# Attention with rank-one scores: bounds by halves, two exponentials after the copies, f16 row scores, another weave

## What was changed

Row scores come from two f16 halves of `sj`, made by two VectorE operations, against an f16 identity; the bounds (`less`, `less_top`) are made after two tiles each; ScalarE runs the exponentials of tiles 0 and 1 ahead of the leaky function of tiles 2 and 3, and those of tiles 2 and 3 in `tail`, each behind the copy of a turned tile; the reciprocal of the sums comes a step later; and all of `ORDER` is redrawn. `SMALL` counts the small operations of a use.

```diff
@@ -43,7 +43,7 @@
 MASKED = -1e30
 SCALE = float(DK) ** -0.5
 SLOPE = 0.2
-SMALL = 3
+SMALL = 5
 STREAMS = 2
 
 
@@ -106,11 +106,11 @@
 
 
 
-ORDER = ("22220220202220222002222002222022020022022202000222201011011010110101110101101100",
-         "01010001010001000001010111011100111011101111101110010010001011100100010111101100",
-         "11011011010000000100000000101010111011100111011100111110111001000001111001000011",
-         "11101100111010110000100000000100001100101110111011101111111101011001000001000010",
-         "0001010001101011011111001111111111011101000110100001010101010100101011111111")
+ORDER = ("20222220202202022220220200222020022202222202000222210001111010111011011101101001",
+         "01000001010001000001010111011100111111011111011010010010000111101001011001111011",
+         "00110100011001000000000000011010110111001111110111111100010100100010111011000001",
+         "11101100110110100101000100000000000110101110110111101111111110100110100100000101",
+         "0000000000110110111110110111111111100100001010000101100111101010101011111111")
 
 
 def build(nc, x, adj, Wq, Wk, Wv, Wo, attn_w, attn_b, W1, b1, W2, b2, g1, beta1, g2, beta2,
@@ -146,6 +146,9 @@
         mask_self_pair = sb("mask_self", [P, STREAMS, NT, NT, P], BF16)
         mask_self = [mask_self_pair[:, s, :, :, :] for s in range(STREAMS)]
         ident_bf = sb("ident_bf", [P, P], BF16)
+        ident_half = sb("ident_half", [P, P], F16)
+        sj_hi = sb("sj_hi", [P, STREAMS, NT], F16)
+        sj_lo = sb("sj_lo", [P, STREAMS, NT], F16)
         Y = sb("y", [P, NT, D], F32)
         hT_hi = [sb(f"hT_hi{s}", [P, ND, N], F16) for s in range(2)]
         hT_lo = [sb(f"hT_lo{s}", [P, ND, N], F16) for s in range(2)]
@@ -686,6 +690,7 @@
                                             base=0, pattern=[[-1, P]], channel_multiplier=1).then_inc(ident_ready, 1)
                     pool.wait_ge(ident_ready, 5)
                     nc.gpsimd.tensor_copy(ident_bf[:, :], ident[:, :]).then_inc(ident_ready, 1)
+                    nc.gpsimd.tensor_copy(ident_half[:, :], ident[:, :]).then_inc(ident_ready, 1)
                     norm(0, 0)
                     for s in range(STREAMS):
 
@@ -974,11 +979,12 @@
 
                 def row_scores(s, use):
 
-                    pe.wait_ge(dot_done[s], dots_of(use) if use else NT)
+                    pe.wait_ge(halves_done[s], 2 * use + 2)
                     free.wait("P0")
                     for t in range(NT):
-                        last = nc.tensor.matmul(PB[0][:, t * P:t * P + P], sml[:, s, 1, t:t + 1].to_broadcast([P, P]),
-                                                ident[:, :], start=True, stop=True)
+                        for half in (sj_hi, sj_lo):
+                            last = nc.tensor.matmul(PB[0][:, t * P:t * P + P], half[:, s, t:t + 1].to_broadcast([P, P]),
+                                                    ident_half[:, :], start=half is sj_hi, stop=half is sj_lo)
                     last.then_inc(sj_ready[s], 1)
                     free.by("P0", (z_ready[s], NT * (use + 1)))
 
@@ -1289,19 +1295,30 @@
                     if use < USE_L2:
                         yield from idle(2)
                     act.wait_ge(small_done[s], SMALL * n + 1)
-                    for t in range(NT):
-                        act.wait_ge(z_ready[s], NT * use + t + 1)
-                        nc.scalar.activation(PR[:, s, t, :], ZS[s][:, t, :], ACT.Prelu, bias=sml[:, s, 2, t:t + 1],
-                                             alpha=SLOPE).then_inc(leaky_ready[s], 1)
-                        if t % 2:
-                            yield
-                    yield
-                    act.wait_ge(small_done[s], SMALL * n + SMALL)
-                    for t in range(NT):
-                        act.wait_ge(leaky_ready[s], NT * n + t + 1)
-                        nc.scalar.activation(PR[:, s, t, :], PR[:, s, t, :], ACT.Exp, bias=less_top[:, s, t:t + 1],
-                                             accum_out=RSUM[:, s, 0, t:t + 1]).then_inc(p_ready[s], 1)
-                    yield
+                    leaky(s, use, 0)
+                    leaky(s, use, 1)
+                    yield
+                    exponential(s, use, 0)
+                    exponential(s, use, 1)
+                    leaky(s, use, 2)
+                    leaky(s, use, 3)
+                    yield
+                    yield
+                    yield
+
+                def leaky(s, use, t):
+
+                    act.wait_ge(z_ready[s], NT * use + t + 1)
+                    nc.scalar.activation(PR[:, s, t, :], ZS[s][:, t, :], ACT.Prelu, bias=sml[:, s, 2, t:t + 1],
+                                         alpha=SLOPE).then_inc(leaky_ready[s], 1)
+
+                def exponential(s, use, t):
+
+                    n = use if use < USE_L2 else 3
+                    act.wait_ge(small_done[s], SMALL * n + (3 if t < 2 else 5))
+                    act.wait_ge(leaky_ready[s], NT * n + t + 1)
+                    nc.scalar.activation(PR[:, s, t, :], PR[:, s, t, :], ACT.Exp, bias=less_top[:, s, t:t + 1],
+                                         accum_out=RSUM[:, s, 0, t:t + 1]).then_inc(p_ready[s], 1)
 
                 def tail(s, use):
                     for i in range(len(tail_steps)):
@@ -1311,6 +1328,8 @@
                             free.wait(f"PTH{t}")
                             nc.scalar.activation(PTH[:, t, :], PB[t % 2][:, :], ACT.Copy).then_inc(pt_hi[s], 1)
                             free.by(f"PTH{t}", (agg_ps[s], NT * use + t + 1))
+                        if t < 2 and not odd and use != USE_L2:
+                            exponential(s, use, t + 2)
                         if use >= USE_L2 and t >= 3 and odd:
                             exp_below(s, use - USE_L2, t - 3)
                         yield
@@ -1508,6 +1527,13 @@
                                                in1=a_bc[:, use, a, :], scale=1.0, scalar=0.0, op0=ALU.mult,
                                                op1=ALU.add, accum_out=dst[:, t:t + 1]).then_inc(dot_done[s], 1)
 
+                def halves(s, use):
+
+                    v.tensor_copy(sj_hi[:, s, :], sml[:, s, 1, :]).then_inc(halves_done[s], 1)
+                    dve.wait_ge(halves_done[s], 2 * use + 1)
+                    v.tensor_tensor(sj_lo[:, s, :], sml[:, s, 1, :], sj_hi[:, s, :], ALU.subtract)\
+                        .then_inc(halves_done[s], 1)
+
                 def last_norm(s, l):
 
                     for t in range(NT):
@@ -1543,6 +1569,8 @@
                     if use == 0:
                         dve.wait_ge(xn_ready[s], 1)
                         dots(s, use, sj, 1)
+                        dve.wait_ge(dot_done[s], NT)
+                        halves(s, use)
                         yield
                         dots(s, use, si, 0)
                         dve.wait_ge(dot_done[s], DOTS)
@@ -1566,14 +1594,17 @@
                                                in1=m[s][:, t, :, :].rearrange("p j q -> p (j q)"), scale=1.0,
                                                scalar=-3e38, op0=ALU.add, op1=ALU.max,
                                                accum_out=top[:, t:t + 1]).then_inc(z_ready[s], 1)
+                        if t % 2:
+                            h = slice(t - 1, t + 1)
+                            dve.wait_ge(z_ready[s], NT * use + t + 1)
+                            dve.wait_ge(small_done[s], k + t)
+                            v.scalar_tensor_tensor(less[:, h], top[:, h], -1.0, c[:, h], ALU.mult, ALU.subtract)\
+                                .then_inc(small_done[s], 1)
+                            dve.wait_ge(small_done[s], k + t + 1)
+                            v.scalar_tensor_tensor(less_top[:, s, h], less[:, h], SLOPE, less[:, h], ALU.mult, ALU.min)\
+                                .then_inc(small_done[s], 1)
                         if t == 1:
                             yield
-                    dve.wait_ge(z_ready[s], NT * (use + 1))
-                    dve.wait_ge(small_done[s], k + 1)
-                    v.scalar_tensor_tensor(less, top, -1.0, c, ALU.mult, ALU.subtract).then_inc(small_done[s], 1)
-                    dve.wait_ge(small_done[s], k + 2)
-                    v.scalar_tensor_tensor(less_top[:, s, :], less, SLOPE, less, ALU.mult, ALU.min)\
-                        .then_inc(small_done[s], 1)
                     if use == USE_L3:
                         lower_x(s, L1N + 2)
                     yield from idle(3)
@@ -1589,7 +1620,7 @@
                             dve.wait_ge(pt_hi[s], NT * use + i + 1)
                             v.tensor_tensor(PTL[:, i, :], PB[i % 2][:, :], PTH[:, i, :], ALU.subtract)\
                                 .then_inc(pt_lo[s], 1)
-                        if i == 1:
+                        if i == 2:
                             dve.wait_ge(p_ready[s], NT * (use + 1))
                             v.reciprocal(RINV[:, s, 0, :], RSUM[:, s, 0, :]).then_inc(rinv_ready[s], 1)
```

(4 more changed lines are left out.)

## The computation

```python
def _L1_gnn_ref(...):
    for l in range(attn_w.shape[0]):
        si = x @ attn_w[l, :d]
        sj = x @ attn_w[l, d:]
        scores = si[:, :, None] + sj[:, None, :] + attn_b[l]
        scores = jnp.where(scores >= 0, scores, 0.2 * scores)
        scores = jnp.where(mask, scores, -jnp.inf)
        attn = jax.nn.softmax(scores, axis=-1)
        agg = jnp.einsum('bij,bjd->bid', attn, x)
        h = layernorm(x + agg, g1[l], beta1[l])
        ff = jax.nn.gelu(h @ W1[l] + b1[l], approximate=False) @ W2[l] + b2[l]
        x = layernorm(h + ff, g2[l], beta2[l])
    return x
# _L3_gnn_ref: Wh = h @ W; e = leaky_relu(Wh @ a1 + (Wh @ a2)^T, 0.2); masked softmax; elu(attention @ Wh)
# around each layer: h = maximum(layernorm(x), 0); x = x + layer(h, adj, ...); x is (16, 512, 256) f32
```

## Where the time went without the edit

| | |
|---|---|
| median of three runs | 468.99 us |
| the profiled execution, its own time | 467.45 us |
| its span, slowest core | 466.0 us |
| TensorE busy | 386.6 us (83%) |
| VectorE busy | 308.2 us (66%) |
| ScalarE busy | 254.5 us (55%) |
| TensorE in the chain that ended last | 58% |
| VectorE, ScalarE, issue in that chain | 19%, 12%, 7% |

### Its profile

How to read it: one execution, slowest core, us unless ns; L and a number is a source line. 1 busy time by engine, 2 the same in 40 slices (tenths; PEclk the granted TensorE clock), 3 DMA queues, 4 the chain that set the end, 5 groups by cost and what they waited for, 6 DMA issues and landing times.

```text
span 466.0 us, 7532 instructions; the slowest of 8 cores (459.7 to 466.0 us)
## 1 busy us (share of the span) xinstructions
PE 386.6 (83%) x2666; PEld 246.7 (53%) x2666; DVE 308.2 (66%) x890; ACT 254.5 (55%) x464; POOL 78.8 (17%) x93
## 2 busy tenths in 40 slices
PE   4979997999898189989569998857998997899666
PEld 4533233263337167746456665546764664657455
DVE  5787763626426955694698467588537758878767
ACT  2333436545772393537666553747556445565785
POOL 3210410422100150401115100102010100110000
PEclk9876999999999679999989999979999999899799
DMA  7357769642000034110003000000000000000002
GB/s 200 126 152 165 251 91 264 73 154 92 0 1 1 0 47 136 45 47 1 0 1 47 1 0 1 1 1 0 1 3 0 1 1 0 2 0 1 1 1 91
DMA packets 22660, 23.33 MB, mean 50 GB/s; under 512 B 7120, under 2 KB 18528, under 8 KB 22368
## 3 DMA queue, kind: packets, MB, share of 16 engines
q1 hardware_dynamic: 18288, 19.57, 14.5%
q0 software_dynamic: 4208, 3.28, 5.4%
q10 hardware_dynamic: 128, 0.02, 0.0%
HBM read 22.96 MB, written 3.15 MB: 56 GB/s over the span
## 4 chain that ended last, share of the span: by engine, by line
PE 58%; DVE 19%; ACT 12%; issue 7%; DMA 2%; POOL 0%; SPq 0%; POOLq 0%; ACTq 0%; DVEq 0%
PE Y L858 5%; PE U L423 5%; PE U L424 5%; PE U L425 5%; PE Y L423 4%; PE Y L424 4%; PE Y L425 4%; PE G L423 3%; PE G L424 3%; PE G L425 3%; PE U L794 3%; ACT probs L1302 2%; PE U L796 2%; DVE arena L1663 2%; PE P L1018 2%
## 5 line engine op out<-in xcount | busy, mean ns | idle before, releaser
L1643 DVE TENSOR_TENSOR arena<-U,arena 128x512 f16<-128x512 f32 x48 | 33.2, 691 | 60.6 <-ACT U L1334 60.4
L1334 ACT ACTIVATE arena<-U,b_col 128x512 f16<-128x512 f32 x48 | 32.9, 686 | 64.8 <-PE Y L425 53.8
L1211 ACT ACTIVATE arena<-U 128x512 f32<-128x512 f32 x64 | 36.2, 597 | 35.7 <-PE U L796 35.0
L410 POOL TENSOR_TENSOR rstd<-ve,minus_half 128x4 f32<-128x4 f32 x20 | 20.2, 1012 | 203.4 <-DVE mean_neg L540 203.4
L423 PE MATMUL Y<-weights_hi,arena 128*128 128x256 f16 x192 | 52.3, 272 | 1.6 <-DVE arena L1643 1.6
L425 PE MATMUL Y<-weights_hi,arena 128*128 128x256 f16 x192 | 52.3, 273 | 0.0
L424 PE MATMUL Y<-weights_lo,arena 128*128 128x256 f16 x192 | 52.3, 273 | 0.0
L423 PE MATMUL U<-hT_hi,weights_hi 128*128 128x512 f16 x112 | 42.8, 382 | 6.4 <-DVE arena L1643 3.7
L423 PE MATMUL G<-arena 128*128 128x256 f16 x160 | 44.6, 279 | 2.9 <-DVE arena L1601 2.9
L424 PE MATMUL G<-arena 128*128 128x256 f16 x160 | 44.5, 278 | 0.0
L425 PE MATMUL G<-arena 128*128 128x256 f16 x160 | 44.4, 278 | 0.0
(11 more groups left out here) (261 smaller groups left out, 906.8 us busy)
## 6 DMA issues: line engine op xcount, KB each, us to landing
arena<-in_L_gnn_W SPq DMA_DIRECT2D x5, 1024.0 KB, 6.1
weights_hi<-in_L_gnn_W POOLq DMA_DIRECT2D x6, 512.0 KB, 7.7
qk_parts<-arena SPq DMA_DIRECT2D x8, 256.0 KB, 4.5
arena<-qk_parts SPq DMA_DIRECT2D x12, 128.0 KB, 3.1
x<-in_x SPq DMA_DIRECT2D x2, 512.0 KB, 8.4
z<-in_adj SPq DMA_DIRECT2D x1, 1024.0 KB, 11.0
probs<-in_adj SPq DMA_DIRECT2D x1, 1024.0 KB, 6.7
mask_self<-in_L_gnn_W SPq DMA_DIRECT2D x1, 1024.0 KB, 12.3
```

The source lines that it names most:

```text
L1211: nc.scalar.activation(PT[:, i % (2 * HG), :], U[i % 2][:, :], ACT.Exp, scale=SCALE)\
L1334: nc.scalar.activation(dst, U[c % 2][:, :], ACT.Gelu, bias=b1_col[:, l, c:c + 1]).then_inc(g_ready[s], 1)
L1643: v.tensor_tensor(GL[:, c % 2, :], U[c % 2][:, :], GH[:, c % 2, :], ALU.subtract)\
```

## Expected

Between feed-forward stretches TensorE waits for VectorE (20.1 us at the f32 transposes), with ScalarE's exponentials and first copy before it. Sum: 469 - 2 (row scores) - 4 (exponentials) + 3 (small operations) = 466 us, range 459.5 to 472.5.

## On the chip

The kernel now needs 1.4% less time.

The changed kernel takes 461.05 us (median of four runs, 460.29 to 461.99) against 467.75 us for the kernel before (four runs, 466.47 to 469.42). The ratio is 0.9856, with an interval of 0.9809 to 0.9903: 6.7 us less, 1.4%.

A forecast was written before the change was run, and what follows sets the result against it.

The forecast's parts named there:

- row scores: In the attention chain: eight f16 products at about 0.8 us replace f32 ones of 2.02 and 1.72; 2 us off over six uses.
- small operations: On VectorE: 28 more bound and half-making operations of 0.16 us, 4.5 us, of which 3 us added on the path.
- Exponentials: On ScalarE before the first copy: two moved behind it free it 1.4 us earlier; 4 us off over eight uses.
- The weave: Redrawn order puts long VectorE operations ahead of those TensorE awaits, or splits Gelu stretches with two or three table loads: 475 us.

## Looking back

### Why the time fell, and why the prediction was only partly right

The change makes the kernel 1.4% faster, 461.05 us for 467.75 (ratio 0.9856, 0.9809 to 0.9903). The forecast was 466.0 us, within 459.5 to 472.5: the direction and the range held. The size did not: the forecast took 3 us off the 469 us it started from, and 6.7 us came off. Its likeliest case was "within 1%" (0.51); what came, faster by over 1%, had 0.37. That the range held owes something to luck, as two of the three terms, 2 us off for row scores and 3 us on for small operations, did not show and nearly cancel, and the third came by another mechanism.

**The main cause.** Two of the parts, the redrawn order of the steps and the early place of two exponentials (ahead of the leaky function of tiles 2 and 3), work only together. With the order string alone the kernel took 472.31 us (ratio 1.0087, 1.006 to 1.0115). With all the code in the old order it took 480.39 us (1.0257, 1.0216 to 1.0298). With the new order and all the code, but these two exponentials back behind that leaky function, it took 469.76 us (1.0035, 1.001 to 1.006), 8.7 us above the changed kernel; in the old order the same early place costs 13.1 us (480.39 for 467.25). Each core has two streams, a graph each. The new order keeps the leaky function and scores of one stream from splitting a Gelu pair of the other, which is worth 0.9 and 1.3 us from the end of one stream's feed-forward to that of the other's in the first two rounds (26.6 and 27.0 us to 25.7), by moving the scores of tiles 2 and 3 behind the last Gelu. That alone lengthens the way from there to the next aggregation from 17.8 to 22.0 and 20.5 us, as ScalarE waits for VectorE and then has a table load and four exponentials ahead of its first copy. Two exponentials that start before the scores of tiles 2 and 3 are made hide the table load and most of themselves behind VectorE: from the last Gelu to the first copy ScalarE takes 3.97 us, for 6.86 with the order alone and 6.03 with only these two put back, and the way is 18.2 and 17.8 us again. The last attention (layer 3) gains 1.4 us (37.1 to 35.7), and it too needs both: 37.0 us with the order alone, 40.0 with all the code in the old order.

**The clock.** The gain itself does not come from TensorE's granted clock: the mean granted clock of all runs is 0.952 before and 0.951 after. But the clock is a part of what the order alone loses. On the longer way to the next aggregation it falls from 0.90 before to 0.77 and 0.75 (median cores), behind TensorE's waits. With the order alone TensorE is busy for 41.9 us at 1.2 GHz, for 32.9 us in the changed kernel; an estimate from these two is that the clock makes at most 4.5 of the 11.3 us between them.

**Row scores, predicted 2 us off the end: no gain measured.** With f32 row scores put back in the changed kernel, it took 460.74 us (0.9848, 0.9819 to 0.9877), for 461.05. The 2.02 and 1.72 us that they had in the chain of waits were not 1 us of gain each: f16 made them shorter, 0.62 us for 1.16 in one use, but VectorE was at other work when they came. The prediction saw the 0.31 us that VectorE waited, and still counted 2 us. Its two prices were also taken where the clock was at 1.2 GHz; at 2.4 GHz the same f32 row scores took 1.16 and 0.89 us.

**Exponentials, predicted 4 us off: the step that failed.** It priced the move by the earlier copy (2 x 0.71 us), with the weave held fixed, and gave nothing to the stream that waits for the table load. What counts there is what the early place covers, not the copy. With all code but the early place, in the old order, the first copy came 1.27 us earlier (2.88 us behind the last Gelu for 4.15), but the next aggregation ended only 0.3 us earlier, and the whole stood at 467.25 us (0.998, 0.9955 to 1.0005). The size is off too: in the new order the early place is worth 8.7 us. The place behind the copies, with the bounds made after two tiles each, is worth some 2.9 us (472.71 us without both moves, for 469.76), and that is less sure, as the two intervals overlap (1.0052 to 1.012, and 1.001 to 1.006).

**Small VectorE operations, predicted 3 us on the path: not seen as such.** VectorE is busy 311.1 us for 308.2, 2.9 us more where 4.5 were counted. But the run in the old order with all of the code and the two exponentials late, 467.25 us, is not slower than before; what row scores, copies and small operations do together lies between 2.1 us off and 0.2 us on.

**The weave (the order), predicted only as a danger.** The prediction feared that the redrawn weave would split the Gelu stretches, with two or three more table loads, for 475 us. The danger was real, but in the old order: with all the code there, exponentials stand between Gelus, with 11 table loads in place of 7, and it takes 480.39 us, 13.1 us more than the same code with late exponentials. Of these, 2.2 and 6.3 us lie in the two rounds with the extra loads, and 2.8 us in layer 3, which has none and where the early exponentials stood ahead of the other stream's copies. The Trainium skill, "ScalarE: Activation LUTs", section "Table sets: the hidden batching unit", asks to batch activations by table set and to do all of one set before switching; the traces agree, with loads of 1.28 us only at the start and at the changes between Gelu and exponential. The new string keeps the exponentials out of the Gelus, and no term of the sum stood for what it gained. What each position in the string does was not tried apart. With the new order alone, layer 2 is 1.0 us shorter (46.4 for 47.4 us), and so is the stretch of round 1 up to the end of the first stream's feed-forward by 1.2 us (33.8 to 32.6); why was not followed.

### What to carry to other kernels

When the order of a static schedule and the work in its steps change together, price the pair: here each alone lost 0.9% and 2.6%, and together they gained 1.4%. Before pricing an operation that moves earlier, ask what it will run beside (a table load, a wait for another engine), and on ScalarE whether the new place lies between functions of another table. Shortening an operation to which its reader comes late gives nothing, even if the chain of waits lists it.

### What was not expected of the hardware

A table load takes 1283 ns every time (it was the same in all kernels, 7 or 11 of them per core). But four more of them, with the exponentials and leaky activations between them, made two rounds 2.2 and 6.3 us longer, since the Gelu behind them and TensorE's products waited as well. In the second of the two, TensorE waited 4.75 us, and then the clock was at 1.2 GHz for 3.4 us, in a stretch that has a granted clock of 1.00 without these loads and 0.91 with them. An f16 product started every 0.21 us there, and every 0.11 us at 2.4 GHz. The leaky function needed no load of its own: it ran behind Gelu and behind exponentials alike. The next exponential started 1.30 us after the start of the load (222.40 to 223.70). The Trainium skill's "ScalarE: Activation LUTs", section "What ACT_TABLE_LOAD costs", gives 1283 ns for the load and about 1380 ns more for a drain; the first agrees with these traces, and the second is not there: the load at 222.40 us began 0.02 us after the last Gelu's end (222.38). Here the measurement decides.
